# The second layer's norms, state space, mixer and store moved into the decoders' block as one pipeline over batches

### What is the reference?

```python
h = h + _L0_ffn_ref(_layernorm(h), ...)                  # experts; decoders come last
h = h + _L1_attn_ref(_layernorm(h), A_log, B_mat, C_mat, D_vec, dt_w, dt_b, gamma, beta)
h = h + _L1_ffn_ref(_layernorm(h), W1, b1, W2, b2)

def _L1_attn_ref(x, ...):
    dt = sigmoid(einsum('bsd,od->bso', x, dt_w) + dt_b) * (0.1 - 0.001) + 0.001
    dA = exp(dt * -exp(A_log))
    dBu = dt * einsum('nd,bsd->bsn', B_mat, x)
    hs = scan over s of: h = dA * h + dBu
    y = einsum('dn,bsn->bsd', C_mat, hs) + D_vec * x
    mu, var = mean(y), var(y)                            # over the 128 features
    return (y - mu) * rsqrt(var + 1e-5) * gamma + beta

def _L1_ffn_ref(x, W1, b1, W2, b2):                      # tril over the features
    return gelu(x @ tril(W1).T + b1) @ tril(W2).T + b2
```

### What was edited?

The five phases behind the decoders are removed from the list, and their work is put into the block of `experts_after`. All twelve small inputs are loaded behind the last decoder loads, on the same queue. The first norm (IN) is taken batch by batch as soon as the last expert's addition for that batch is made. The state space still goes in pairs of batches. Its product with D is a matmul with a diagonal matrix that is prepared on the host, accumulated into the same PSUM bank as the product with C. The norm of the state space (OWN) takes its statistics from that bank, and a fused operation subtracts the mean and multiplies by gamma; another multiplies by the inverse deviation and adds h + beta, which GpSimd has added before. The last norm (OUT) is applied by ScalarE. The results of a batch are stored when it is finished, and PSUM banks are shared between stages.

```diff
+    HALVES = B // 2
+    IN, OWN, OUT = range(3)
+    TURN_BANKS = {IN: (4, 5, 3, 4), OUT: (7, 6, 0, 1)}
+    DT_BANKS, U_BANKS = (6, 0), (7, 1)
+    STATE_BANKS = (5, 2, 3, 4)
...
+                def load_tail():
+                    for dst, src in ((bT, d["B_T"]), (dtw, d["dt_w"]), (alog, d["A_log"]), (cT, d["C_T"]),
+                                     (dtb, d["dt_b"].partition_broadcast(P)), (diag, d["D_diag"]),
+                                     (gamma, d["gamma"].partition_broadcast(P)), (beta, d["beta"].partition_broadcast(P)),
+                                     (mw, d["mix_w"]), (keep, d["tril_T"]), (b1, d["mix_b1"]),
+                                     (b2, d["mix_b2"].partition_broadcast(P))):
+                        sp.dma_start(dst[:], src).then_inc(tail_in, 16)
...
+                load_tail()
+                for b in range(B):
+                    sp.wait_ge(finished, b + 1)
+                    sp.dma_start(d["out"].rearrange("(t p) d -> p t d", p=P)[:, b * BT:(b + 1) * BT],
+                                 result[:, b * BT:(b + 1) * BT]).then_inc(stored, 16)
+                sp.wait_ge(stored, 16 * B)
+            @block.gpsimd
+            def _(pool):
+                pool.wait_ge(tail_in, TAIL_LOADS * 16)
+                nc.gpsimd.tensor_copy(dtw_wide[:], dtw[:, 0:1].broadcast_to([P, NST])).then_inc(wide_ready, 1)
+                nc.gpsimd.tensor_tensor(wm[:], mw[:], keep[:].unsqueeze(1).broadcast_to([P, 2, P]), ALU.mult
+                                        ).then_inc(masked, 1)
+                for b in range(B):
+                    of = slice(b * BT, (b + 1) * BT)
+                    pool.wait_ge(summed, BT * (STEPS - B + b + 1))
+                    nc.gpsimd.tensor_tensor(hbeta[:, of], core.h[:, of], beta[:].unsqueeze(1).broadcast_to([P, BT, D]),
+                                            ALU.add).then_inc(beta_added, 1)
+                for b in range(B):
+                    of = slice(b * BT, (b + 1) * BT)
+                    pool.wait_ge(h2_done, BT * (b + 1))
+                    nc.gpsimd.tensor_tensor(hb[:, of], h2[:, of], b2[:].unsqueeze(1).broadcast_to([P, BT, D]),
+                                            ALU.add).then_inc(hb_done, 1)
...
+                def turn(norm, b):
+                    pe.wait_ge(n_normed[norm], BT * (b + 1))
+                    if norm == IN:
+                        if b < 2:
+                            pe.wait_ge(hid_kept, 4 * STEPS)
+                        elif b == 2:
+                            pe.wait_ge(gate_kept, 4 * STEPS)
+                        else:
+                            pe.wait_ge(n_kept[IN], 1)
+                    elif b == 0:
+                        pe.wait_ge(dbu_done, 1)
+                    elif b == 1:
+                        pe.wait_ge(sig_done, 1)
+                    elif b == 2:
+                        pe.wait_ge(sig_done, 2)
+                    else:
+                        pe.wait_ge(dbu_done, 2)
+                    for t in range(BT):
+                        last = nc.tensor.transpose(bank[TURN_BANKS[norm][b]][:, t * P:(t + 1) * P], core.xn[:, b * BT + t],
+                                                   core.ident[:])
+                    last.then_inc(n_turned[norm], 1)
+                def steps_and_inputs(b):
+                    half = slice(b % 2 * NST, (b % 2 + 1) * NST)
+                    x = core.xT[:, b * S:(b + 1) * S]
+                    pe.wait_ge(n_kept[IN], b + 1)
+                    if b == 0:
+                        pe.wait_ge(hid_kept, 4 * STEPS)
+                        pe.wait_ge(wide_ready, 1)
+                        pe.wait_ge(tail_in, TAIL_LOADS * 16)
+                    elif b == 2:
+                        pe.wait_ge(d1_kept, KH * STEPS)
+                    nc.tensor.matmul(bank[DT_BANKS[b // 2]][half, :], dtw_wide[:], x, start=True, stop=True)
+                    nc.tensor.matmul(bank[U_BANKS[b // 2]][half, :], bT[:], x, start=True, stop=True).then_inc(dtu_mm, 1)
+                def feed_through(b):
+                    if b == 0:
+                        pe.wait_ge(n_kept[IN], 2)
+                    elif b == 1:
+                        pe.wait_ge(y_kept, STEPS)
+                    else:
+                        pe.wait_ge(n_kept[IN], b + 1)
+                    for t in range(BT):
+                        at = b * S + t * P
+                        nc.tensor.matmul(bank[STATE_BANKS[b]][:, t * D:(t + 1) * D], core.xT[:, at:at + P], diag[:],
+                                         start=t == 0, stop=False)
+                def read_states(b):
+                    half = slice(b % 2 * NST, (b % 2 + 1) * NST)
+                    pe.wait_ge(scanned, b // 2 + 1)
+                    for t in range(BT):
+                        last = nc.tensor.matmul(bank[STATE_BANKS[b]][:, t * D:(t + 1) * D],
+                                                st[half, b // 2, t * P:(t + 1) * P], cT[half, :], start=False, stop=t == BT - 1)
+                    last.then_inc(y2_mm, 1)
+                def mix1(b):
+                    pe.wait_ge(masked, 1)
+                    pe.wait_ge(n_kept[OUT], b + 1)
+                    pe.wait_ge(h2_done, BT * (b + 1))
+                    nc.tensor.matmul(bank[STATE_BANKS[b]][:], wm[:, 0], core.xT[:, b * S:(b + 1) * S], start=True,
+                                     stop=True).then_inc(mixed1, 1)
+                def mix2(b):
+                    pe.wait_ge(acted, b + 1)
+                    for t in range(BT):
+                        last = nc.tensor.matmul(bank[TURN_BANKS[OUT][b]][:, t * D:(t + 1) * D],
+                                                act_out[:, b, t * P:(t + 1) * P], wm[:, 1], start=True, stop=True)
+                    last.then_inc(mixed2, 1)
                 decode1(STEPS - 1)
+                turn(IN, 0)
                 pe.wait_ge(y_kept, STEPS - 1)
                 decode2(STEPS - 1)
+                turn(IN, 1)
+                steps_and_inputs(0)
+                turn(IN, 2)
+                steps_and_inputs(1)
+                for b in range(3):
+                    feed_through(b)
+                steps_and_inputs(2)
+                turn(IN, 3)
+                read_states(0)
+                steps_and_inputs(3)
+                feed_through(3)
+                for b in range(1, B):
+                    read_states(b)
+                for half in range(2):
+                    for b in (2 * half, 2 * half + 1):
+                        turn(OUT, b)
+                        mix1(b)
+                    for b in (2 * half, 2 * half + 1):
+                        mix2(b)
...
+                def root_of(norm, b):
+                    of = slice(b * BT, (b + 1) * BT)
+                    act.wait_ge(n_var[norm], b + 1)
+                    nc.scalar.activation(norm_std[:, norm, of], norm_var[:, norm, of], ACT.Sqrt).then_inc(n_std[norm], 1)
+                def keep_turned(norm, b):
+                    act.wait_ge(n_turned[norm], b + 1)
+                    nc.scalar.activation(core.xT[:, b * S:(b + 1) * S], bank[TURN_BANKS[norm][b]][:], ACT.Copy
+                                         ).then_inc(n_kept[norm], 1)
+                def sigmoid(pair):
+                    act.wait_ge(dtu_mm, 2 * pair + 2)
+                    nc.scalar.activation(sig[:, pair], bank[DT_BANKS[pair]][:], ACT.Sigmoid, bias=dtb[:, 0:1]
+                                         ).then_inc(sig_done, 1)
+                def decay(pair):
+                    act.wait_ge(a_ready, 1)
+                    act.wait_ge(dt_done, pair + 1)
+                    nc.scalar.activation(da[:, pair], dt[:, pair], ACT.Exp, scale=nega[:, 0:1]).then_inc(da_done, 1)
+                def normalise(b):
+                    act.wait_ge(n_shift[OUT], b + 1)
+                    for t in range(b * BT, (b + 1) * BT):
+                        nc.scalar.activation(core.xn[:, t], h2[:, t], ACT.Identity, scale=norm_rstd[:, OUT, t:t + 1],
+                                             bias=shift[:, t:t + 1]).then_inc(n_normed[OUT], 1)
+                def bend(b):
+                    act.wait_ge(mixed1, b + 1)
+                    nc.scalar.activation(act_out[:, b], bank[STATE_BANKS[b]][:], ACT.Gelu, bias=b1[:, 0:1]
+                                         ).then_inc(acted, 1)
...
+                    if s >= STEPS - 2:
+                        root_of(IN, s - STEPS + 2)
                 decode1(STEPS - 1)
+                keep_turned(IN, 0)
+                root_of(IN, 2)
                 root(STEPS - 1)
+                keep_turned(IN, 1)
+                keep_turned(IN, 2)
+                act.wait_ge(tail_in, TAIL_LOADS * 16)
+                sigmoid(0)
+                nc.scalar.activation(a[:], alog[:], ACT.Exp).then_inc(a_exp, 1)
+                root_of(IN, 3)
+                decay(0)
+                keep_turned(IN, 3)
+                sigmoid(1)
+                decay(1)
+                root_of(OWN, 0)
+                root_of(OWN, 1)
```

(194 more changed lines are left out.)

51 lines of the change are left out of this document (removed).

### What does the profiler show before the change?

One profiled execution on the slowest core, in us unless ns is written; L12 is line 12 of the kernel. 1 busy time (PEld: TensorE's weight loads), 2 busy tenths in 40 slices (PEclk: granted clock), 3 DMA queues, 4 the chain that ended last, 5 costly groups with the idle time before them and its releaser, 6 DMA issues. The chain is left out here.

```text
span 5244.2 us, 258310 instructions
## 1 busy us (share of the span) xinstructions
PE 5011.5 (96%) x108704; PEld 3523.4 (67%) x108704; DVE 4117.5 (79%) x19249; ACT 2392.4 (46%) x8343; POOL 1150.5 (22%) x5133
## 2 busy tenths in 40 slices
PE   7989799999999996999999999999999999998995
PEld 4656333333333335999999999899999999984442
DVE  3857666666666648999999999999999999991225
ACT  2734565555555535444444444444444444442332
POOL 0000011111111102333333333333333333330000
PEclk9989899999999998999999999999999999999997
DMA  0034554544545431111111011111111011102210
GB/s 15 1 99 144 135 90 89 112 101 84 126 89 121 91 134 49 37 31 27 41 25 41 17 41 25 41 29 29 41 25 41 17 41 25 41 1 89 72 42 13
DMA packets 378787, 302.27 MB, mean 58 GB/s; under 512 B 146105, under 2 KB 357561, under 8 KB 372954
## 3 DMA queue, kind: packets, MB, share of 16 engines
q1 hardware_dynamic: 378382, 298.20, 23.9%
HBM read 179.14 MB, written 119.01 MB: 57 GB/s over the span
## 5 line engine op out<-in xcount | busy, mean ns | idle before, releaser
L1439 PE MATMUL bank<-lparts,lstate 128*32 128x256 bf16 x98304 | 2697.0, 273 | 55.9 <-PEq L1382 46.8
L1439 PEld LDWEIGHTS bank<-lparts,lstate 128*32 128x32 bf16 x98304 | 2457.4, 97 | 296.1 <-issue 47.6
L1450 DVE STREAM_TRANSPOSE ltz<-bank 128x256 f32<-128x256 f32 x2048 | 920.7, 450 | 9.5 <-PE bank L1439 4.0
L1514 ACT ACTIVATE ltc<-lgc 128x16 f32<-128x16 f32 x2049 | 443.1, 216 | 1030.4 <-DVE lgc L1471 1030.4
L1528 POOL TENSOR_TENSOR wh<-lgate,ltc 128x16 f32<-128x16 f32 x2052 | 471.1, 230 | 1798.6 <-ACT ltc L1514 1727.9
L1255 ACT ACTIVATE wh<-bank 128x512 f32<-128x512 f32 x1024 | 550.0, 600 | 481.9 <-PE bank L1042 481.5
L1167 DVE TENSOR_REDUCE bnegmax<-bank 128x1 f32<-128x512 f32 x1024 | 654.0, 682 | 129.0 <-PE bank L1024 128.5
L1509 ACT ACTIVATE lgate<-lz 128x48 f32<-128x48 f32 x2048 | 498.9, 244 | 521.4 <-DVE lz L1461 521.4
L1535 POOL COPY ltz<-wh 128x64 f32<-128x64 f32 x2048 | 604.1, 295 | 0.0
L1457 DVE TENSOR_TENSOR lhalf<-ltz 128x128 f32<-128x128 f32 x2048 | 581.9, 284 | 10.2 <-POOL ltz L1535 6.1
L1104 PE MATMUL bank<-xT,bw 128*128 128x512 f32 x1024 | 489.4, 602 | 2.7 <-DVE bzs L1188 1.9
(11 more groups left out here) (208 smaller groups left out, 4294.2 us busy)
## 6 DMA issues: line engine op xcount, KB each, us to landing
zx<-bzs SPq DMA_DIRECT2D x32, 2048.0 KB, 7.3
wh<-zx SPq DMA_DIRECT2D x64, 1024.0 KB, 7.4
qk<-eparts SPq DMA_DIRECT2D x96, 256.0 KB, 2.8
bqp<-qk SPq DMA_DIRECT2D x192, 128.0 KB, 4.8
bkp<-qk SPq DMA_DIRECT2D x192, 128.0 KB, 8.1
hs<-wh SPq DMA_DIRECT2D x32, 512.0 KB, 5.8
cmemT<-hs SPq DMA_DIRECT2D x32, 512.0 KB, 4.5
vx<-evx SPq DMA_DIRECT2D x16, 544.0 KB, 4.2
```

The lines of the kernel that those rows point to most:

```text
L1439: last = nc.tensor.matmul(bank[x][32 * q:32 * q + 32, 0:256], top[:, x, e, k].rearrange("p m r -> p (m r)"), parts[:, way, g, k, n, e, q], ...
L1450: nc.vector.transpose(tz[:, x].rearrange("p (n w) -> p n w", w=SLOT)[:, :, 0:32], bank[x][:, 0:256].rearrange("p (n c) -> p n c", n=BLOCKS ...
L1514: nc.scalar.activation(tc[:, x], gc[:, x, 1], ACT.Tanh).then_inc(tanhed[x], 1)
```

### How long did it take before?

| what | value |
|---|---|
| time, median of 3 | 5243.91 us (5242.98 to 5244.2) |
| the profiled execution: its own time | 5246.02 us |
| its span in the profile | 5244.2 us |
| TensorE busy over the span | 5011.5 us (96%) |
| VectorE busy | 4117.5 us (79%) |
| ScalarE busy | 2392.4 us (46%) |
| granted TensorE clock, mean (1 is full) | 0.978 |

### What was expected?

TensorE bounds the decoders' block until its last matmuls, then one engine at a time works through five phases. A chain mostly on VectorE was to take 61 us against 85.9, 25 saved: 5219 us, between 5210 and 5229.

### What happened to the run time?

New time over old: 0.9954, so close to no change.

The changed kernel takes 5220.3 us (median of 6, 5218.64 to 5224.37) against 5244.06 us before: a ratio of 0.9954, 95% interval 0.9943 to 0.9965, or 24 us less. Its profiled execution took 5218.64 us, with a span of 5216.8.

A forecast was written before the change was run, and what follows sets the result against it.

The forecast's parts named there:

- Norm work put ahead of the last addition: Decoders' last steps: norm work placed before the last addition into h delays that addition by 4 us.
- VectorE's work behind it: Behind the last addition: statistics 12.6, centring and adding 10, normalising 1.3, turns 1.6, steps, inputs and scans 4.7; 30 us.
- Waits on ScalarE and TensorE in the front half: Front half of the new pipeline: these waits, with 1.28 us for each table change, cost about 5 us.
- Handovers that can't be seen: Stretch behind the decoders: an allowance of 5 us for handovers between engines that the prediction couldn't see.
- From the last statistics to the last addition: Last pair of batches: root, normalise, turn, Gelu, second matmul and addition take about 12 us.
- The store: End of the kernel: a store of a quarter of the size takes 5 us against 5.85 before.
- the mixer's wait for loads: Mixer's small loads: the same wait as the state space's, 5.64 us on ScalarE, removed from the path.
- the boundaries between phases: Second layer's phases: five boundaries, all on the path, are removed, the first of 1.65 us.
- the norm under the decoders: Last three of 16 decoder steps: two thirds of the first norm move where VectorE idles, off the path.
- The feared way to the other side: VectorE and ScalarE queues run serially, GpSimd slows VectorE, moved norms delay decoders: near 5248 us; no separate chance given.

### Why was the prediction right?

**The main cause.** The mark below is the end of VectorE's last product of the decoders' gates. What follows it went from 98.9 to 73.3 us, 25.7 less; the timed difference is 24. Added to the kernel before one by one, issuing the twelve small loads under the decoders took 10.8 us off this tail, the new arithmetic of the state space 6.9 more, moving the first norm into the decoders' block 2.9, and making one pipeline of the later stages the last 5.0. The largest single part is therefore no overlap of arithmetic at all, but two waits for small loads that had been issued at the start of their phases. The medians agree for the loads (10.7 us less) and for the loads with the arithmetic (16.9 less, tail 17.7 less). The sizes of the two smaller parts rest on single traces; the medians, measured in different sets of runs, put them at 3.6 and 3.3. About 1.1 us of the 5.0 is no gain of the pipeline: in the kernels in phases with the new arithmetic and early loads a VectorE copy was held up that long beside GpSimd, so that there the arithmetic is worth up to 8.0 and the pipeline 3.9.

**Forecast 5219 us, measured 5220.3.** The prediction took the 85.9 us between the last addition into h and the end, and forecast 61 for it, with these terms:

- Norm work put ahead of the last addition delays it by 4 us: 16.6 us behind the mark instead of 13.0, so 3.6.
- VectorE's work behind it is 30 us: from the last addition (5160.2) to the end of the last statistics (5198.6) VectorE was busy for 27.2 of 38.4 us, so this term was 2.8 too large. Its other 3.4 us lie in the stretch behind, which has a term of its own.
- Waits on ScalarE and TensorE in the front half cost about 5 us: **this term was mis-sized.** VectorE idled for 10.4 us there, from 5160.2 to 5182.5. Of that, 6.1 are waits for TensorE to read the states, 4.1 of them between the two batches of the first pair, where TensorE first multiplies the fourth batch's steps, inputs and feed-through, in a stretch with a mean granted clock of 0.60 (the levels are 0.5 and 1). Another 3.9 are waits on ScalarE. The prediction counted the 1.28 us table loads, and not the matmuls put between the pair nor their clock. With Sigmoid and Exp replaced so that no table changes in the state space (its results are then others), the tail was 66.0 us, 7.3 shorter: some 4 us for the table changes, and 3.3 because the same matmuls then ran at full clock. Why the clock fell in one kernel and not in the other stays open.
- Handovers that can't be seen, 5 us: this allowance hid the miss. Behind the front half VectorE's queue is full, and up to the last statistics only another 0.8 us are lost. The two terms together were 10, and 11.2 was measured.
- From the last statistics to the last addition 12 us: 5198.6 to 5211.5, so 12.9. The store 5 us: 5.3.

Together that is 60.2 us against the 61 forecast. That the total comes so near is in part luck: the waits of the front half were twice their term, and an allowance without a source and 2.8 us too many for VectorE's work covered them.

The prediction listed what the change removes but put no price on it beyond single rows, so it didn't say which part brings most. It named the mixer's wait for loads as the same wait again; from the first issue to the first use it was 4.2 us before, and the state space's 6.9. It counted the boundaries between phases among the gains; but the pipeline without them, with its first norm behind the last addition, was no shorter than the phases with the same loads and arithmetic.

**What it said of the norm under the decoders** holds, but for a reason that it didn't give. It took VectorE's idle time there as free room for two thirds of a norm. With the norm put back behind the last addition, the pipeline took 5233.6 us and its tail 9.3 us more, so that it was even 1.4 us longer than phases over all 16 tiles with the same loads and arithmetic. The delay goes through to ScalarE's first sigmoid: 17.3 us behind the mark with the norm under the decoders, 26.8 with it behind, so 9.5 later, which accounts for the 9.3. The long alternation of ScalarE, TensorE and VectorE over two pairs starts from there. Of the 13.8 us between the last addition and this sigmoid with the norm behind, 6.4 are VectorE's statistics of three batches and the normalising of the first two, and 6.0 the turns, copies and matmuls that follow; the early norm puts all of them beside the last decoder step, and only 0.65 us are left. The same move in the phase kernel gave 2.9 us, since its state space waits for the fourth batch and for the boundary.

**The feared way to the other side** (serial queues, and GpSimd slowing VectorE, 5248 us) came only in small part. VectorE waited 3.9 us on ScalarE in the front half, but the decoder steps keep their distance: the last two batches' gate products are 25.82 us apart in both kernels (5142.93 less 5117.11 before, 5141.22 less 5115.40 after), and only the last addition comes 3.6 us later. GpSimd's additions ran beside VectorE's statistics, which kept their mean (280 to 283 ns, 274 to 281 before); the fused operations took 342 and 348 ns against 347 before.

### What carries over to other kernels?

Look first at small loads issued at the start of a phase, and put them under the phase before: that was 10.8 of 25.7 us, for the least change to the code. A pipeline over batches paid here only when its first link started early (tail 73.3 us against 78.3 for phases, and 82.6 against 81.2 otherwise); move the first link under the previous stage, or measure that the pipeline beats whole-width phases. When forecasting such a chain, count what TensorE does between two links, at the clock that it had in that stretch, and not only the work of the busiest engine.

### What did the runs show of the hardware?

- A simple VectorE operation can stand still for the length of a GpSimd instruction. The copy into 64 columns took 0.20 us without GpSimd and 1.29 us (5174.32 to 5175.61) when it started 0.02 us behind the first of GpSimd's additions, which take some 1.24 us each; a second kernel shows the same (1.30 us). The Trainium skill, "SBUF — State Buffer", section "SBUF: two separate sides", describes ports that the two engines share under an exclusive lock: when VectorE's instruction is one of those that need them, whichever starts first holds them for its whole instruction. These two traces agree with it for the copy; which mode the copy ran in, no trace shows. Statistics beside GpSimd weren't slowed (0.87 us for four in the changed kernel, with and without it).
- ScalarE's change of table cost 1.32 us from the end of one activation (5161.53, the first sigmoid of the changed kernel) to the start of the next (5162.85), and the load of 1283 ns begins at 5161.55. The Trainium skill, "ScalarE: Activation LUTs", section "What ACT_TABLE_LOAD costs", has the same 1283 ns and adds a drain of about 1380 ns to each switch; no such gap is in this trace, and the measurement decides.
- TensorE's granted clock in a short stretch changes what a chain costs: the 32 matmuls that read the states took 5.13 us at 0.50 in the kernel before and 2.83 at 1.00 with the new arithmetic alone, where 32 more matmuls stand just ahead of them.
